# Gates as wide products with stationary gate columns, and bias products in the loop's second step

### What does this kernel compute?

```python
# cross-attention: q = layernorm(x), k = v = ctx
x = jnp.concatenate([q, k, v], axis=-1)
ig = x @ igate_kernel + igate_bias            # 3*128 -> 4 gates a token
fg = x @ fgate_kernel + fgate_bias
cs = jnp.cumsum(jax.nn.log_sigmoid(fg), axis=2)
log_D = where(ltr, cs - swapaxes(cs, 2, 3), -inf) + swapaxes(ig, 2, 3)
max_log_D = jnp.max(log_D, axis=-1, keepdims=True)
C = einsum('bhsd,bhtd->bhst', qh, kh) / sqrt(DH) * jnp.exp(log_D - max_log_D)
normalizer = maximum(abs(sum(C, axis=-1, keepdims=True)), exp(-max_log_D))
h = einsum('bhst,bhtd->bhsd', C / (normalizer + EPS), vh)
# six layers
x = attn_layer(shift_tokens(x), Wqkv[i], q_scale[i], k_scale[i], Wo[i]) + x
x = ffn_layer(shift_tokens(x), ln_g[i], ln_b[i], W1[i], b1[i], W2[i], b2[i]) + x
# in ffn_layer: xn = (x - mu) / sqrt(var + 1e-5) * g + bln;  hg = xn @ W1 + b1
```

### What was edited?

The gates of a unit are now two products of 512 columns with the eight gate columns as the stationary operand; ScalarE copies the 8x512 result, four transposes bring it back to tokens in the partitions. `keep_context` moves from ScalarE to VectorE and `x_norm` from VectorE to GpSimd. The gate term of the weights is added in PSUM by two products of 512 columns in `weight_rows` instead of by `log_weights`, and the exponentials read PSUM. The bias products of all layers move from the end of the mixing stage into the second step of the loop, and `scale_w1` of the first layer into the mixing stage; the table load in the loop's step is left out for the first five steps. Some buffers move, `hmix` and `hsq` become single.

```diff
+        gexp = [early_v[:, 0:1024], early_v[:, 1024:2048], early_s[:, 0:1024]]
+        x_cent = [early_s[:, 1024:1536], early_s[:, 1536:2048]]
...
+            def x_norm(u):
+
+                pool.wait_ge(x_rated, u + 1)
+                gps.tensor_tensor(g3(x_cent[u % 2], D), g3(x_cent[u % 2], D), bc(x_var[u % 2], D), ALU.mult).then_inc(x_normed, 1)
...
+                since(pe, rows_kept, u - 1)
+                mm(SC[u % 2][0:8, :], wg[:, 0, :], xlT[u], start=True, stop=False)
+                mm(SC[u % 2][0:8, :], wg_kv[:], cT[u], start=False, stop=True).then_inc(gates_mm, 1)
+
+            def gate_transposes(u):
+
+                pe.wait_ge(rows_kept, u + 1)
                 since(pe, gates_kept, 2 * u - 2)
                 for k in range(4):
-                    o = SC[u % 2][:, 8 * k:8 * k + 8]
-                    mm(o, xlT[u][:, k * 128:(k + 1) * 128], wg[:, 0, :], start=True, stop=False)
-                    last = mm(o, cT[u][:, k * 128:(k + 1) * 128], wg_kv[:], start=False, stop=True)
-                last.then_inc(gates_mm, 1)
-
-            def bias_products(layers):
-
-                for layer in layers:
+                    last = nc.tensor.transpose(OT[u % 2][:, 8 * k:8 * k + 8], graw[u % 2][0:8, k * 128:(k + 1) * 128], ident[0:8, 0:8])
+                last.then_inc(gates_back, 1)
+
+            def bias_products_at(q, L, *before):
+
+                if not opening(q, 1) or not isinstance(L, int) or L > 0:
+                    return
+                free(pe, before)
+                pe.wait_ge(ld_w1, 16)
+                pe.wait_ge(ld_bias, 16 * (DEPTH - 1))
+                pe.wait_ge(ld_vec, 16)
+                for layer in range(DEPTH):
                     shift = vecs_all[:, layer * NVEC + 1:layer * NVEC + 2]
                     for part in range(2):
                         for c in range(3):
                             o, j = part * FF + c * 128, 6 * layer + 3 * part + c
-                            last = mm(QKV[1][0:FCH[c], j:j + 1], w1_all[layer][:, o:o + FCH[c]], shift, start=True, stop=True)
+                            last = mm(TURN[0][0][0:FCH[c], j:j + 1], w1_all[layer][:, o:o + FCH[c]], shift, start=True, stop=True)
                 last.then_inc(bias_mm, 1)
+                pe.wait_ge(vec_ready, 1)
...
-                since(pe, g_added, u)
+                since(pe, g_exp, u)
                 since(pe, x1_kept, u - 4)
                 for h in range(2):
                     mm(TP[h][:, :], twin[HALVES[h], :], causal_b[HALVES[h], :], start=True, stop=True)
+                for h in range(2):
+                    chosen = ident[:, 64 * h + 8 * u:64 * h + 8 * u + 8].unsqueeze(2).broadcast_to([128, 8, 64])
+                    mm(TP[h][:, :], gro[:, 3, :], chosen, start=False, stop=True, skip_group_check=True)
...
             pe.wait_ge(const_made, 7)
-            for u in range(UNITS + 2):
+            pe.wait_ge(small_ready, 1)
+            for u in range(UNITS + 3):
                 if unit(u):
                     context_transposes(u)
                 if unit(u - 1):
                     norm_transposes(u - 1)
                 if unit(u - 2):
                     gate_products(u - 2)
-
+                if unit(u - 3):
+                    gate_transposes(u - 3)
+
+            pe.wait_ge(gates_kept, 2 * UNITS)
             pe.wait_ge(scan_step, 4)
             nc.tensor.transpose(OT[0][:, 0:128], gpk[:, 3, :], ident[:])
             nc.tensor.transpose(OT[0][:, 128:256], gpk[:, 0, :], ident[:]).then_inc(scan_step, 1)
 
-            pe.wait_ge(scan_step, 8)
-            nc.tensor.transpose(OT[1][:, 0:128], gro[:, 3, :], ident[:]).then_inc(a_mm, 1)
+            pe.wait_ge(scan_step, 7)
             weight_rows(0)
...
-            pe.wait_ge(ld_bias, 16 * DEPTH)
-            pe.wait_ge(ld_vec, 16)
-            bias_products(range(0, 4))
             x1_transposes(UNITS - 2)
-            bias_products(range(4, DEPTH))
+            pe.wait_ge(x1_kept, UNITS - 1)
             x1_transposes(UNITS - 1)
-            pe.wait_ge(small_ready, 1)
-            pe.wait_ge(vec_ready, 1)
+            pe.wait_ge(tabs_ready, 1)
             pe.wait_ge(x1_kept, UNITS)
...
                 project(k, 0, 1, opening(q, 0), L, [(v_evac, k - 1, 4 * k - 1)])
+                bias_products_at(q, L, [(rope_done, k - 1, 8 * k)])
                 transposes(k - 1, 0, 0, [(rope_done, k - 1, 8 * k)])
...
-            def exp_ln_tables():
-
-                nc.scalar.preload_act_table_set("natural_log_exp_and_others")
+            def exp_ln_tables(p=0):
+
+                if live(p):
+                    nc.scalar.preload_act_table_set("natural_log_exp_and_others")
...
-            def keep_context(u):
-
-                act.wait_ge(ct_mm, u + 1)
-                nc.scalar.copy(cT[u], QKV[u % 2][:]).then_inc(ct_kept, 1)
+            def keep_rows(u):
+
+                act.wait_ge(gates_mm, u + 1)
+                since(act, gates_back, u - 1)
+                nc.scalar.copy(graw[u % 2][0:8, :], SC[u % 2][0:8, :]).then_inc(rows_kept, 1)
...
-                act.wait_ge(g_added, u + 1)
-                fn(gexp[u % 3], gexp[u % 3], ACT.Exp).then_inc(g_exp, 1)
+                act.wait_ge(rows_mm, u + 1)
+                since(act, mixed_mm, u - 2)
+                for k in range(2):
+                    last = fn(gexp[u % 3][:, k * 512:(k + 1) * 512], TP[k][:], ACT.Exp)
+                last.then_inc(g_exp, 1)
+                if u == 0:
+                    act.wait_ge(em_mm, 1)
+                    fn(em_tok, OT[0][:, 0:128], ACT.Exp).then_inc(em_kept, 1)
...
-                exp_ln_tables()
+                exp_ln_tables(k - 5)
...
+                if i == 6:
+                    act.wait_ge(gain_ready, 1)
+                    scale_w1(0)
             act.wait_ge(x1_kept, UNITS)
-            act.wait_ge(vec_ready, 1)
-            scale_w1(0)
...
-            def x_norm(u):
-
-                dve.wait_ge(x_rated, u + 1)
-                tt(g3(centred[u % 2], D), g3(centred[u % 2], D), bc(x_var[u % 2], D), ALU.mult).then_inc(x_normed, 1)
+            def keep_context(u):
+
+                dve.wait_ge(ct_mm, u + 1)
+                v.tensor_copy(cT[u], QKV[u % 2][:]).then_inc(ct_kept, 1)
...
+            def add_biases_at(q, L):
+
+                if not opening(q, 1) or not isinstance(L, int) or L > 0:
+                    return
                 biases = vecs_all[:].rearrange("p (l v) -> p l v", v=NVEC)[:, :, 3:9]
-                shifts = QKV[1][:, 0:6 * DEPTH].rearrange("p (l v) -> p l v", v=6)
-                dve.wait_ge(bias_mm, 2)
+                shifts = TURN[0][0][:, 0:6 * DEPTH].rearrange("p (l v) -> p l v", v=6)
+                dve.wait_ge(bias_mm, 1)
                 for part in range(2):
                     full, rest = slice(3 * part, 3 * part + 2), slice(3 * part + 2, 3 * part + 3)
                     tt(biases[:, :, full], shifts[:, :, full], biases[:, :, full], ALU.add)
                     last = tt(biases[0:FCH[2], :, rest], shifts[0:FCH[2], :, rest], biases[0:FCH[2], :, rest], ALU.add)
                 last.then_inc(bias_mm, 1)
-                dve.wait_ge(bias_mm, 3)
-                v.tensor_copy(vecs[:], vecs_all[:, 0:NVEC])
-                v.tensor_copy(gain[:], vecs_all[:, 0:1]).then_inc(vec_ready, 1)
+                dve.wait_ge(bias_mm, 2)
+                v.tensor_copy(vecs[:], vecs_all[:, 0:NVEC]).then_inc(vec_ready, 1)
...
+            for u in range(UNITS + 4):
                 if unit(u):
                     x_sum_of(u)
+                    keep_context(u)
+                    x_centre(u)
                 if unit(u - 1):
                     c_sum_of(u - 1)
-                if unit(u):
-                    x_centre(u)
-                if unit(u - 3):
-                    keep_gates(u - 3)
-                if unit(u - 1):
-                    x_norm(u - 1)
+                if unit(u - 4):
+                    keep_gates(u - 4)
...
-            def log_weights(u):
-
-                if not unit(u):
-                    return
-                dve.wait_ge(rows_mm, u + 1)
-                if u == 0:
-                    dve.wait_ge(a_kept, 1)
-                since(dve, mixed_mm, u - 2)
-                for k in range(2):
-                    a = heads(a_tok, u)[:, k, :]
-                    last = tt(g3(gexp[u % 3][:, k * 512:(k + 1) * 512], S), g3(TP[k][:], S), bc(a, S), ALU.add)
-                last.then_inc(g_added, 1)
...
             def step(k, q, L):
 
+                add_biases_at(q, L)
                 new_tables_at(k, opening(q, 0), L)
                 rotary(k, 0, 0)
```

More of the change, by code:

```diff
@@ L156, in transformer_program @@
         flat_es = es[:].rearrange("p a n -> p (a n)")
-        gexp = [arena[:, 8320:9344], arena[:, 9344:10368], flat_es[:, 0:1024]]
-        gpk = arena[:, 10368:10880].rearrange("p (f n) -> p f n", f=4)
-        gro = g8(arena[:, 10880:11904])
-        band_f = arena[:, 11904:11968]
[L161 to L167, removed]
```

(113 more changed lines are left out.)

### Where does the old version spend its time?

How to read it: one execution, slowest core, us unless ns; L and a number is a source line. 1 busy time by engine, 2 the same in 40 slices (tenths; PEclk the granted TensorE clock), 3 DMA queues, 4 the chain that set the end, 5 groups by cost and what they waited for, 6 DMA issues and landing times.

```text
span 3013.5 us, 107450 instructions
## 1 busy us (share of the span) xinstructions
PE 2836.8 (94%) x38748; PEld 2298.8 (76%) x38748; DVE 2627.5 (87%) x4740; ACT 2316.3 (77%) x4228; POOL 2347.8 (78%) x2199
## 2 busy tenths in 40 slices
PE   7889999999999999999999999999999999999998
PEld 6767777777777777777777777777777777777776
DVE  5589898998989898988989898898989898988985
ACT  3467878878787878778787878878787887788785
POOL 1588888887888887788887878787788888787883
PEclk9599999999999999999999999999999999999999
DMA  4000000000000000000001000000000000000001
GB/s 134 23 2 2 0 0 0 0 14 26 1 0 0 0 14 25 2 0 0 0 2 37 2 0 0 0 1 14 26 1 0 0 1 14 5 1 0 0 0 29
DMA packets 23086, 28.27 MB, mean 9 GB/s; under 512 B 6480, under 2 KB 19792, under 8 KB 22096
## 3 DMA queue, kind: packets, MB, share of 16 engines
q1 hardware_dynamic: 22864, 25.34, 2.7%
HBM read 23.24 MB, written 2.10 MB: 8 GB/s over the span
## 4 chain that ended last, share of the span: by engine, by line
PE 73%; ACT 12%; issue 9%; DVE 3%; POOL 2%; ACTq 1%; DMA 0%; POOLq 0%; SPq 0%; DVEq 0%
PE o L742 10%; PE s L698 6%; PE s L711 6%; PE p L669 4%; PE p L681 4%; PE o L784 4%; PE o L729 3%; ACT vt L1021 3%; PE p L670 3%; PE p L671 3%; PE o L681 3%; PE s L681 3%; PE p L771 3%; PE o L771 2%; ACT oT L1060 2%
## 5 line engine op out<-in xcount | busy, mean ns | idle before, releaser
L426 POOL TENSOR_TENSOR arena<-arena 128x512 f32<-128x512 f32 x768 | 968.1, 1281 | 27.2 <-POOL xs_lo L415 19.6
L435 POOL TENSOR_TENSOR arena<-arena,rinv 128x512 f32<-128x512 f32 x768 | 778.1, 1044 | 187.5 <-DVE rinv L1445 168.8
L444 POOL TENSOR_TENSOR es<-es,sinv 128x1024 f32<-128x1024 f32 x192 | 365.5, 1903 | 285.7 <-DVE sinv L1486 285.7
L1406 DVE TENSOR_REDUCE ss<-sq 128x8 f32<-128x512 f32 x768 | 504.1, 677 | 1.3 <-ACT sq L1012 1.3
L669 PE MATMUL p<-w_hi,xs_hi 128*128 128x512 f32 x576 | 283.0, 491 | 115.0 <-ACT vt L1021 82.7
L1416 DVE TENSOR_TENSOR arena<-p,tabs 128x512 f32<-128x512 f32 x288 | 197.1, 684 | 198.3 <-ACT sq L1012 198.2
L742 PE MATMUL o<-oT,wo_s 128*128 128x256 f32 x1536 | 347.1, 379 | 0.0
L1012 ACT ACTIVATE sq<-p 128x512 f32<-128x512 f32 x288 | 177.1, 615 | 193.6 <-PE p L671 193.0
L742 PEld LDWEIGHTS o<-oT,wo_s 128*128 128x128 f32 x1536 | 291.3, 190 | 43.2
L1040 ACT ACTIVATE es<-es 128x1024 f32<-128x1024 f32 x192 | 202.5, 1055 | 97.4 <-DVE es L1469 97.2
L1460 DVE TENSOR_REDUCE smax<-s 128x16 f32<-128x1024 f32 x192 | 235.0, 1224 | 9.1 <-PE s L698 8.9
(11 more groups left out here) (232 smaller groups left out, 7443.1 us busy)
## 6 DMA issues: line engine op xcount, KB each, us to landing
w_raw<-in_wqkv SPq DMA_DIRECT2D x6, 1536.0 KB, 7.2
wo_s<-in_wo SPq DMA_DIRECT2D x6, 512.0 KB, 3.7
out_x<-xtok SPq DMA_DIRECT2D x8, 256.0 KB, 3.0
w_raw<-in_w SPq DMA_DIRECT2D x6, 341.0 KB, 4.0
xtok<-in_x SPq DMA_DIRECT2D x3, 512.0 KB, 7.2
arena<-in_ctx SPq DMA_DIRECT2D x3, 512.0 KB, 7.1
w_s<-in_w SPq DMA_DIRECT2D x6, 192.0 KB, 2.4
oT<-in_w SPq DMA_DIRECT2D x3, 341.0 KB, 6.8
```

What stands on the lines that cost most here:

```text
L426: gps.tensor_tensor(ad[:, c, :], cr[:, c, :], ur[:, c, :], ALU.add).then_inc(add_done, 1)
L435: gps.tensor_tensor(g3(ad[:, c, :], DH), g3(ad[:, c, :], DH), bc(rinv[:, 8 * c:8 * c + 8], DH), ALU.mult).then_inc(rv_done, 1)
L444: gps.tensor_tensor(g3(es[:, a, :], S), g3(es[:, a, :], S), bc(sinv[:, a, :], S), ALU.mult).then_inc(pn_ready, 1)
L1406: v.tensor_reduce(ss[:, 8 * c:8 * c + 8], g3(sq[:, u, :], DH), AX_X, ALU.add).then_inc(ss_red, 1)
```

### What were the times without the change?

| what | value |
|---|---|
| time, median of 3 runs | 3013.07 us (3012.09 to 3014.18) |
| profiled execution | 3015.32 us, its span 3013.5 us |
| TensorE busy | 2836.8 us (94%) |
| VectorE, GpSimd, ScalarE busy | 2627.5, 2347.8, 2316.3 us |
| output product `out_product` (L742), 768 products of 128x256 in 1536 records | 347.1 us busy |
| chain of waits, by engine | PE 73%, ACT 12%, issue 9%, DVE 3%, POOL 2% |

### What was predicted before the run?

Before the loop no single engine was taken to bound the kernel. Terms -5.5 + 5 + 4 - 5.8 + 12 gave about +9.7 us, trimmed to +7: 3020 us, 8 in 10 between 3006 and 3031.

### Faster or slower?

The edit hardly moved the run time (+0.5%).

The changed kernel takes 3030.09 us (median of five runs, 3027.83 to 3030.84) against 3014.18 us for the kernel before on the same chip: a ratio of 1.005, 95% interval 1.0037 to 1.0063. It is slower by about 16 us.

What follows compares the result with a forecast made beforehand.

Steps and rivals of the forecast that it cites:

- four places: Gate stage, mixing stage, the stretch before the loop and its second step: -5.5, +5 and +4, -5.8, +12 us.
- Step 1: Loop's second step: VectorE opens it by waiting for the bias products, all 36 about 13.5 us; about 12 us lost.
- Just before the loop: Last x1_transposes come about 3.6 us sooner; table load (1.28 us) and weight scaling (0.9 us) leave the chain: 5.8 us saved.
- The gate stage: TensorE sets it; two wide products replace eight narrow ones, a unit falls from 5.3 to about 4.4 us: 5.5 us saved.
- The mixing stage: log_weights goes, weight_rows gets two more 512-column products: about 5 us lost at its head, 4 us over five later units.
- The first half of this term: Mixing stage: three weight_rows ahead of the first mixed_values, each waiting for the previous one's exponentials: about 5 us lost.
- The second half: Later mixing units, 8.6 us each, TensorE nearly full at half clock; 1.8 us more won't all fit: 4 us lost.
- the strongest way to the other side: Full clock shortens mixing units by a microsecond, half of step 1's stall is hidden: near 3005 us; faster given 0.22.

### Why was the prediction right in its direction and blind to the largest loss?

The prediction said 3020 us, slower by 7, with a range of 3006 to 3031; measured were 3030.09 us, slower by 16. The direction and the range held, but the main cause of the measured outcome is in none of its terms: 12.2 of the 15.3 us more of span are lost at the four jumps back to the head of the layer loop, where TensorE waits for its own code.

- **The layers (predicted nothing, measured 12.2 us).** The prediction priced four places, all ahead of or in the first two steps of the loop, and let the layers run as before. This is the step that failed. At each of the four jumps TensorE now idles 6.3 to 7.0 us, where it idled 4.1 to 4.3 us, 10 us more in all; the first products behind the gap also run longer at the lower clock (a mean of 0.89 in the 30 us around the first such turn, 0.94 before). Together a layer takes 474.7 us and not 471.6. The cause is the place of the loop in TensorE's stream of instructions: with 58 instructions of padding ahead of the loop, which put its head back from instruction 7614 to 7672, the changed kernel's gaps were 4.0 us and its time fell from 3030.09 to 3019.37 us; and the kernel before, with 198 instructions of padding and nothing of the change, got gaps of 6.6 to 7.1 us and took 3033.46 us, 5 us of that for the padding itself. What the gap waits for is seen on the queue that brings instructions: one packet of 16 KB arrives in each gap of about 4 us, two arrive in each gap of 6 to 7 us, 3.0 to 3.8 us apart, in all the kernels measured (136 packets in all before, 140 after, 136 with 58 instructions of padding, 141 with 198). Whether the place of the loop's head or that of the jump at its end decides stays open: the two always moved together.
- **Step 1 (predicted 12 us, measured 11.3).** Right in mechanism and size. The bias products start only when VectorE has ended step 0, and VectorE waits 11.19 us for them. The prediction took 13.5 us for the 36 products from their time at half clock; 11.1 were needed, since the clock was at full until about 165 us: the first 36 records (18 products) took 4.1 us, the last 36 took 7.0 us with the clock at half. Only 0.5 us was caught up later. With the bias products put back ahead of the loop, and the loop at the same place of the stream, the changed kernel took 3010.40 us and not 3019.37; with them alone moved, the kernel before took 3023.60 us and not 3013.87.
- **Just before the loop (predicted 5.8 us won, measured 5.4).** Right: from the last `mixed_values` to the first projection the trace went from 2.8 to 8.2 us ahead; 3 us are the earlier last copy of x1, the rest the table load and the weight scaling that left the chain.
- **The gate stage (predicted 5.5 us won, measured 3.4).** The unit came down from 5.3 to 4.6 us and not to 4.4: TensorE no longer sets it. It waits in each unit for GpSimd's `x_norm`, which the change put there (1.23 us below), and from 21 to 42 us the chain of waits holds no work of TensorE but runs through VectorE and ScalarE. Near the end of the stage the clock fell as well, and the pair of products at 44.5 us took 3.3 us. One unit:

```profile
29.64 0.66 PE L537 MATMUL t<-ident,sq 128*128 128x128 f32 x4 [1.23 <-POOL sq L372]
30.22 1.02 PE L548 MATMUL s<-xT,fh 128*8 128x512 f32 x2
31.08 1.02 PE L549 MATMUL s<-qT,fh 128*8 128x512 f32 x2
32.04 0.41 PE L556 MATMUL o<-ident,arena 8*128 8x8 f32 x4
```

- **The mixing stage (predicted 9 us lost, measured 0.6).** The first half of this term was right: the first `mixed_values` began 2.8 us later though the scan had begun 3.4 us sooner, 6.2 us lost for 5 predicted. The second half, 4 us more lost in the later units, had the wrong sign. It took the unit of 8.6 us at half clock as the rule, which was so only in part (the starts before lay 7.7 to 8.6 us apart there), and added the new products to a nearly full engine. With the wide products in between, the clock stayed at 1.00 from 75 to 110 us, where it had been at 0.50 for 31 of those 35 us; each `mixed_values` took about 2 us, where five of the eight had taken 3.6, and a unit 7.0 to 7.3 us, so that 5.6 us came back. After the last `weight_rows` the clock fell to half, and the unit from 114.0 to 122.7 us took 8.6 us as before. That the wide products raised the clock is read from this order of events; no run tested them without the rest of the change. The prediction had named this rise, together with half of the stall in step 1 hidden, as the strongest way to the other side: the rise came, but of the stall only 0.5 us was made up.

The terms measured, -3.4 + 0.6 - 5.4 + 11.3 + 12.2, make the 15.3 us of span. Without the 12.2 us at the jumps the change would have cost 3 to 4 us (with the 58 instructions of padding it cost 5.5 us, 1.6 of them the padding's own delay of the scan). That the time still fell into the range, 0.9 us inside its upper end, is luck: a loss of 12.2 us that was missed stands against the mixing stage, which came out 8.4 us better than predicted.

### What carries over to other kernels?

A jump back to the head of a long loop costs idle time, and how much depends on where the loop stands in the engine's stream: after any change to the code ahead of such a loop, read the idle "issue" time at its turns, and try a few dozen idle instructions of padding before judging the change by its total (here 58 of them are worth 10.7 us). Work that is taken out of a prologue is not free in the first steps of a software pipeline: where its result is awaited by the engine that bounds those steps, it costs its whole length, 11 us here, though TensorE had been idle for 11.5 of the 50 us from 150 to 200 us before the change. A wide product between narrow ones may pay for part of itself by the clock that the narrow ones then get: here 5.6 us came back of 6.2 lost at the head of the mixing stage.

### What did the runs show that was not expected?

- The gap at the jump back of a TensorE loop of about 4,900 instructions came in two sizes, 3.7 to 4.3 us and 6.3 to 7.1 us, and 58 instructions of shift went from one to the other. The short gap holds one packet of instructions, the long one two, fetched one after the other. VectorE's own idle time at its jump stayed between 1.7 and 2.2 us in all kernels.
- A full-precision product with one moving column and a stationary operand of up to 128 columns took 0.23 us with the clock at full (12 records, six products, in 1.36 us) and 0.39 us at half (36 records in 6.98 us). During these products the clock fell although TensorE was busy without a break (5.00 of 5 us from 165 to 170 us, clock 0.50).
- From 5 to 40 us the clock column of both kernels reads 1.00, but the first clock record in the trace of the kernel before is at 64.7 us, so its 1.00 says nothing there. Four transposes took 1.1 us through the whole gate stage before, as they do at a clock of 0.50 (1.09 us at 144 us), and 0.66 us in the changed kernel from 23 us to 44 us. The durations say that the gate stage before ran at half clock and that most of it, with wide products, ran at full.
